# Listing routed tokens by two classes, with spread gathers, a moved weight product and an expert choice in three parts

### What is the reference?

```python
x = x + 0.5 * ffn(layernorm(x))     # x: 4 batches x 512 tokens x 256
x = x + attn(layernorm(x))          # 3 heads, softmax over the query axis
x = x + 0.5 * ffn(layernorm(x))     # same weights as the first

# ffn: 16 experts, 2 chosen per token, and one shared expert; F = 128
scores = sigmoid(x @ gate_w)
_, selected = top_k(scores + expert_bias, 2)
w = scores[selected]; w = w / (w.sum(-1) + 1e-20)
routed = sum over the chosen e of w_e * (silu(x @ G_e) * (x @ U_e)) @ D_e
out = routed + (silu(x @ G_s) * (x @ U_s)) @ D_s

# attn, per head: Q, K, V = x Wq^T, x Wk^T, x Wv^T; w = softmax(Q K^T / 16, axis=query)
out = mean over heads (w V) @ fc_w.T + fc_b
```

### What does the change do?

The front's choice of experts ran in two parts (tiles 0 to 7, 8 to 15), both behind the last of eight subtractions `front_lo`; it now runs in three (0 to 3, 4 to 7, 8 to 15), the first ahead of the last two subtractions. The list has two classes (the first batch, and the rest) in place of four, so VectorE's list instructions are fewer, and several of their tiles move from SBUF to PSUM: the segment ends, the comparison with them in `count_experts`, and `beyond`. TensorE does the shared expert's products of the second batch ahead of the small product that packs the tiles' experts, in place of behind it. ScalarE makes three weight blocks' high parts ahead of the shared expert's first SiLU. In the pipeline of the first FFN the first batch's eight gathers stand on every second step from 30 to 44 (before: 30 to 41), with its combinations and normalisation moved to fit. The sixth fold moves from step 36 into unit 1 of the attention. The rows `LISTED` and the buffers of four classes are dropped from the declarations.

```diff
     EARLY_SHARED = 2
     SPLIT_AT = 8
+    FRONT_CHOICES = ((0, 4), (4, 8), (8, 16))
...
-    FOLD_STEPS = (8, 15, 22, 29, 32, 36)
-    FOLD_LOADS = {8: 1, 10: 2, 17: 3, 24: 4, 30: 5}
-    FOLD_PLACE = (0, 1, 0, 1, 0, 1)
+    FOLD_STEPS = (8, 15, 22, 29, 32)
+    LAST_FOLD = HEADS * 2 - 1
+    FOLD_LOADS = {8: 1, 10: 2, 17: 3, 24: 4, 37: 5}
+    FOLD_PLACE = (0, 1, 0, 1, 0, 0)
     PIECE_STEPS = (3, 10, 17, 24)
     PIECES = 2 * (B - EARLY_SHARED)
     FIRST_TILES = TB * TOPK + E - 1
-    FIRST_GATHERS = {30: 0, 32: 1, 33: 2, 35: 3, 36: 4, 38: 5, 39: 6, 41: 7}
-    FIRST_COMBINES = {33: 0, 36: 1, 39: 2, 42: 3}
-    FIRST_SCALES = {37: 0, 43: 1}
-    FIRST_NORMS = {40: 0, 44: 1}
-    FIRST_TURNS = {41: 0, 45: 1}
-    FIRST_RSTD = 41
-    FIRST_G_STEPS = {47: 0, 48: 1}
-    FIRST_VALUES_STEP = 49
+    SEGMENTS = 2 * E
+    FIRST_GATHERS = {30: 0, 32: 1, 34: 2, 36: 3, 38: 4, 40: 5, 42: 6, 44: 7}
+    FIRST_COMBINES = {32: 0, 36: 1, 40: 2, 44: 3}
+    FIRST_SCALES = {37: 0, 44: 1}
+    FIRST_NORMS = {39: 0, 45: 1}
+    FIRST_TURNS = {40: 0, 46: 1}
+    FIRST_RSTD = 40
+    FIRST_G_STEPS = {48: 0, 49: 1}
+    FIRST_VALUES_STEP = 50
...
-        RANKED = NT + B
+        RANKED = NT + 2
...
+        beyond = bank[SIDE_BANK][:, 0:(NT - TB) * E].rearrange("p (t e) -> p t e", e=E)
...
-        tile_les = [consts[:, 256:256 + E], tile_le[:]]
-        counted = [consts[:, 280:281], tile_expert]
+        class_cum = consts[:, 240:272].rearrange("p (c e) -> p c e", e=E)
+        next_back, seg_first, seg_le = consts[:, 272:288], consts[:, 288:289 + SEGMENTS], consts[:, 336:336 + SEGMENTS]
+        cum_before = lane[:].rearrange("p k t -> p (k t)")
+        class_start, seg_back, seg_step = (tile_at[:, 24:40], ends[:, 0:E], tile_le[:])
         second = tiles_by_expert(2)
...
                 pe.wait_ge(s_sigmoid, n + 1)
-                if r == 0 and b * TB == SPLIT_AT:
-                    pe.wait_ge(s_biased, 1)
+                if r == 0 and b > 0:
+                    pe.wait_ge(s_biased, min(b, 2))
...
             shared_gu(0, 0)
+            shared_gu(0, 1)
             pack_experts()
-            shared_gu(0, 1)
             index_tokens(0)
             shared_y(0, 0)
...
                 side_pieces(u, b, attn_side, ffn_side)
+                if u == 1:
+                    fold(LAST_FOLD)
                 if u > 0:
...
             keep_score(0)
-            shared_silu(0, 0)
             for n in LOADED[8:11]:
                 split_weight(n)
+            shared_silu(0, 0)
             shared_silu(0, 1)
             shared_hi(0, 0)
...
-                    act.wait_ge(s_fold, len(folds))
+                    act.wait_ge(s_fold, LAST_FOLD)
...
             def list_tiles():
                 nonlocal routed
-                dve.wait_ge(s_xn_out, 16 * B)
-                dve.wait_ge(s_pair_t, FRONT_PAIRS)
-                dve.memset(class_cum[:, 0, :], ROUND).then_inc(s_route, 1)
+                dve.memset(cum_before[:, 0:E], ROUND).then_inc(s_route, 1)
                 dve.memset(seg_first[:, 0:1], 0.0).then_inc(s_route, 1)
                 routed += 2
                 dve.wait_ge(s_route, routed)
                 dve.wait_ge(s_rank, 2)
-                cum = class_cum[:].rearrange("p c e -> p (c e)")
-                chained(dve.tensor_scalar(class_cum[:, 1:, :], rank[:, RANKED - 1:NT - 1:-1, :], (P + 1) / 2.0, ROUND,
-                                          ALU.max, ALU.add))
-                dve.tensor_tensor_scan(seg_first[:, 1:], cum[:, E:], cum[:, 0:LISTED], 0.0, ALU.add, ALU.subtract).then_inc(
-                    s_route, 1)
-                dve.tensor_scalar(class_start[:], class_cum[:, 0:B, :], -ROUND, None, ALU.add).then_inc(s_route, 1)
+                dve.tensor_scalar(class_cum, rank[:, RANKED - 1:NT - 1:-1, :], (P + 1) / 2.0, ROUND,
+                                  ALU.max, ALU.add).then_inc(s_route, 1)
+                dve.tensor_scalar(cum_before[:, E:], rank[:, RANKED - 1, :], (P + 1) / 2.0, ROUND, ALU.max,
+                                  ALU.add).then_inc(s_route, 1)
                 routed += 2
                 dve.wait_ge(s_route, routed)
-                dve.tensor_tensor(seg_back[:], class_start[:],
-                                  seg_first[:, 0:LISTED].rearrange("p (c e) -> p c e", e=E), ALU.subtract).then_inc(s_route, 1)
+                dve.tensor_scalar(class_start, class_cum[:, 0], -ROUND, None, ALU.add).then_inc(s_route, 1)
+                dve.tensor_tensor_scan(seg_first[:, 1:], class_cum.rearrange("p c e -> p (c e)"), cum_before, 0.0, ALU.add,
+                                       ALU.subtract).then_inc(s_route, 1)
+                routed += 2
+                dve.wait_ge(s_route, routed - 1)
+                dve.wait_ge(s_score, 1)
+                dve.tensor_tensor(beyond, rank[:, TB:NT, :], class_start.unsqueeze(1).to_broadcast([P, NT - TB, E]),
+                                  ALU.is_ge).then_inc(s_route, 1)
                 routed += 1
-                at, parts = 0, []
-                for c in range(1, B):
-                    n = NT - c * TB
-                    parts.append(beyond[:, at:at + n, :])
-                    at += n
-                    dve.tensor_tensor(parts[-1], rank[:, c * TB:NT, :], class_start[:, c:c + 1, :].to_broadcast([P, n, E]),
-                                      ALU.is_ge).then_inc(s_route, 1)
-                    routed += 1
+                dve.wait_ge(s_route, routed - 1)
+                dve.tensor_scalar(seg_back, seg_first[:, 0:E], -1.0, None, ALU.mult).then_inc(s_route, 1)
+                dve.tensor_tensor(next_back, class_start, seg_first[:, E:SEGMENTS], ALU.subtract).then_inc(s_route, 1)
+                routed += 2
                 dve.wait_ge(s_route, routed)
-                dve.tensor_tensor(seg_step[:], seg_back[:, 1:], seg_back[:, 0:B - 1], ALU.subtract).then_inc(s_route, 1)
-                dve.tensor_tensor(where, rank[:, 0:NT, :], seg_back[:, 0:1, :].to_broadcast([P, NT, E]),
+                dve.tensor_tensor(seg_step, next_back, seg_back, ALU.subtract).then_inc(s_route, 1)
+                dve.tensor_tensor(where, rank[:, 0:NT, :], seg_back.unsqueeze(1).to_broadcast([P, NT, E]),
                                   ALU.subtract).then_inc(s_route, 1)
                 routed += 2
-                dve.wait_ge(s_route, routed)
-                for c in range(1, B):
-                    dve.tensor_tensor(parts[c - 1], parts[c - 1],
-                                      seg_step[:, c - 1:c, :].to_broadcast([P, NT - c * TB, E]), ALU.mult).then_inc(s_route, 1)
-                    routed += 1
-                dve.wait_ge(s_route, routed)
-                for c in range(1, B):
-                    chained(dve.tensor_tensor(where[:, c * TB:], where[:, c * TB:], parts[c - 1], ALU.subtract))
+                dve.wait_ge(s_route, routed - 1)
+                chained(dve.tensor_tensor(beyond, beyond, seg_step.unsqueeze(1).to_broadcast([P, NT - TB, E]), ALU.mult))
+                chained(dve.tensor_tensor(where[:, TB:], where[:, TB:], beyond, ALU.subtract))
 
...
             def count_experts():
-                chained(dve.tensor_scalar(seg_le[:], seg_first[:, 0:LISTED], tile_start, None, ALU.is_le))
-                chained(dve.tensor_tensor(seg_le[:], seg_le[:], expert_step, ALU.mult))
-                dve.tensor_reduce(tile_expert, seg_le[:], AX, ALU.add).then_inc(s_counted, 1)
+                chained(dve.tensor_scalar(seg_le, seg_first[:, 0:SEGMENTS], tile_start, None, ALU.is_le))
+                chained(dve.tensor_tensor(seg_le, seg_le, expert_step, ALU.mult))
+                dve.tensor_reduce(tile_expert, seg_le, AX, ALU.add).then_inc(s_counted, 1)
 
             def pick_tiles():
+                dve.wait_ge(s_xn_out, 16 * B)
+                dve.wait_ge(s_pair_t, FRONT_PAIRS)
                 shape = [P, NT, TOPK, TILE_COLS]
...
             split_weight(2)
-            for n in range(4, FRONT_PAIRS):
-                front_lo(0, n)
-            run(choose(0, 0, SPLIT_AT))
-            run(choose(0, SPLIT_AT, NT))
+            front_lo(0, 4)
+            front_lo(0, 5)
+            run(choose(0, *FRONT_CHOICES[0]))
+            front_lo(0, 6)
+            front_lo(0, 7)
+            for part in FRONT_CHOICES[1:]:
+                run(choose(0, *part))
             list_tiles()
             slots()
             count_experts()
...
                 dve.wait_ge(s_exp, u + 1)
                 dve.reciprocal(row_inv[:, i, :], row_sum[:, i, :]).then_inc(s_inv_sum, 1)
+                if u == 1:
+                    fold_split(LAST_FOLD)
```

More of the change, by code:

```diff
@@ L165, in macaron @@
         with (nc.sbuf_tensor("pick_lane", [P, len(pairs_of), P], F16) as pick_lane,
[L166 to L173, removed]
+              nc.sbuf_tensor("pick_tile", [P, NT, TOPK, TILE_COLS], F16) as pick_tile):
             pass
@@ L277, in macaron @@
         expert_at = top8_at[0:1].rearrange("p t k -> p (t k)").bitcast(I32)[:, 0:AT_LOADS * PER_LOAD]
```

(29 more changed lines are left out.)

### What did one profiled run look like?

One profiled execution on the slowest core, in us unless ns is written; L12 is line 12 of the kernel. 1 busy time (PEld: TensorE's weight loads), 2 busy tenths in 40 slices (PEclk: granted clock), 3 DMA queues, 4 the chain that ended last, 5 costly groups with the idle time before them and its releaser, 6 DMA issues. The chain is left out here.

```text
span 508.0 us, 10176 instructions
## 1 busy us (share of the span) xinstructions
PE 440.3 (87%) x2963; PEld 391.9 (77%) x2963; DVE 346.7 (68%) x1075; ACT 266.5 (52%) x712; POOL 279.3 (55%) x322
## 2 busy tenths in 40 slices
PE   1675589999889899999999999999978879999981
PEld 1343479999778689988888888988867777899971
DVE  6579866556676665467646875676676688777778
ACT  4862546667467444544454444444534554577750
POOL 5274774445772654376443755838748157366660
PEclk9987799999999999999999999999998989999996
DMA  8762246455764210011100111103101457466967
GB/s 293 247 210 81 63 139 195 150 182 166 206 136 99 72 32 1 2 41 43 32 10 21 45 40 45 57 11 121 52 23 67 145 179 249 134 188 193 305 221 254
DMA packets 44468, 60.33 MB, mean 119 GB/s; under 512 B 6080, under 2 KB 36800, under 8 KB 44416
## 3 DMA queue, kind: packets, MB, share of 16 engines
q1 hardware_dynamic: 34688, 37.11, 23.0%
q0 software_dynamic: 7584, 20.98, 14.0%
q10 hardware_dynamic: 2144, 1.60, 1.0%
HBM read 34.75 MB, written 24.91 MB: 117 GB/s over the span
## 5 line engine op out<-in xcount | busy, mean ns | idle before, releaser
L2186 POOL TENSOR_TENSOR e_sp<-raw,e_sp 128x512 fp32r<-128x512 f32 x48 | 62.3, 1297 | 64.5 <-ACT e_sp L1208 63.9
L434 PE MATMUL bank<-v_sp,e_sp 128*128 128x256 f32 x576 | 77.8, 285 | 2.4 <-DVE x_sb L1772 2.0
L434 PEld LDWEIGHTS bank<-v_sp,e_sp 128*128 128x128 f32 x576 | 74.9, 192 | 6.4 <-issue 2.8
L434 PE MATMUL bank<-g_sp,xT 128*128 128x512 f32 x288 | 75.8, 399 | 0.0
L2146 POOL DMA_INDIRECT raw<-xn_dram,gather_at x47 | 46.6, 992 | 31.7 <-PE bank L440 23.3
L1229 ACT ACTIVATE raw<-bank,softmax_row 128x512 f32<-128x512 f32 x48 | 33.2, 691 | 54.4 <-DVE softmax_row L1937 54.0
L2111 POOL DMA_INDIRECT pair_dram<-raw,slot_i x47 | 46.0, 978 | 26.9 <-ACT raw L1095 23.6
L434 PEld LDWEIGHTS bank<-g_sp,xT 128*128 128x128 f32 x288 | 52.2, 191 | 9.6 <-DVE g_sp L1758 0.3
L434 PE MATMUL bank<-w_hi,e_sp 128*128 x188 | 51.6, 297 | 1.1 <-DVE e_sp L1741 0.7
L1741 DVE TENSOR_TENSOR e_sp<-bank,e_sp 128x128 fp32r<-128x128 f32 x94 | 27.2, 289 | 35.1 <-ACT e_sp L1065 34.8
L1937 DVE TENSOR_REDUCE softmax_row<-bank 128x1 f32<-128x512 f32 x48 | 32.9, 686 | 25.0 <-PE bank L434 24.5
(11 more groups left out here) (308 smaller groups left out, 1104.0 us busy)
## 6 DMA issues: line engine op xcount, KB each, us to landing
stage<-slab_dram SPq DMA_DIRECT2D x47, 136.0 KB
y_dram<-stage SPq DMA_DIRECT2D x47, 128.0 KB, 2.6
late_pair<-pair_dram SPq DMA_DIRECT2D x16, 256.0 KB, 4.5
slab_dram<-stage SPq DMA_DIRECT2D x17, 136.0 KB
stage<-in_w_pack SPq DMA_DIRECT2D x6, 384.0 KB, 5.2
stage_more<-in_w_pack SPq DMA_DIRECT2D x6, 384.0 KB, 3.3
x_sb<-in_x SPq DMA_DIRECT2D x4, 512.0 KB, 7.0
xn_dram<-xn_all SPq DMA_DIRECT2D x4, 512.0 KB, 5.0
```

What stands on the lines that cost most here:

```text
L434: m = pe.matmul(dst, lhs[k][l], rhs[k][r], start=(first and k == 0 and i == 0), stop=(last and k == n - 1 and i == 2), skip_group_check=True)
L2186: pool.tensor_tensor(e_sp[:, i, 1, :], e32[:, i, :], e_sp[:, i, 0, :].bitcast(F32), ALU.subtract).then_inc(s_e_lo, 1)
```

### How fast was the old version?

| what | value |
|---|---|
| time, median of 3 runs | 507.49 us (506.5 to 507.61) |
| profiled execution, its own time | 509.23 us |
| span of the profiled execution | 508.0 us |
| busy share: TensorE, VectorE, GpSimd, ScalarE | 87%, 68%, 55%, 52% |
| mean granted TensorE clock | 0.968 |
| TensorE busy from 28 to 36, 36 to 46, 46 to 56, 56 to 65 us | 4.75, 4.29, 6.93, 6.50 us |
| VectorE busy in the same stretches | 7.24, 8.98, 9.97, 5.27 us |
| TensorE busy from 65 to 112, 112 to 120, 120 to 132 us | 45.37, 8.00, 11.22 us |
| TensorE busy from 132 to 145, 145 to 152, 152 to 160, 160 to 172 us | 11.29, 5.50, 7.44, 10.52 us |

### What did the forecast say?

VectorE was taken as the bound where the list is made; the front's terms summed to a first gather about 3.0 us earlier, half a microsecond more possible, against plus 0.3 for the pipeline: 504.5 us, range 502.0 to 507.0.

### What happened to the run time?

Run time went down by 1.0%.

The changed kernel takes 501.69 us (median of 4 runs, 501.02 to 502.45), beside 507.0 us for the kernel before: a ratio of 0.9895, 95% interval 0.9873 to 0.9917, so 5.3 us faster. The forecast was 504.5 us with a range of 502.0 to 507.0: the direction held, the gain was about twice the forecast, and the time lies 0.3 us under the range. On two other chips the same kernel gave ratios of 0.9890 (0.9871 to 0.9910) and 0.9899 (0.9883 to 0.9915).

The account below looks back on a forecast made before the run.

Parts of the forecast that it names:

- the spread of the gathers: In the first FFN's pipeline: smooths TensorE but moves the last combination two steps later; counted as nil.
- the sixth fold's move into the attention: The fold, 1.89 us of TensorE, leaves a stretch with idle time for the attention's start, which also has some: plus 0.3 us.
- the list's shortening: In the front's list, three pairs of instructions become one each, against a few small new ones: minus 0.8 us.
- The count of experts: Behind the list, two VectorE comparisons fall to 0.2 us each with PSUM operands and 32 elements: minus 3.0 us.
- the saving at the first gather: At the first FFN's first gather, about 3.0 us earlier; what VectorE saves there should reach the end almost whole.
- The three-part choice: In the front, fills part of a VectorE gap but repeats fixed costs and delays the last logits: about plus 0.2 us.
- The packing product: Behind the count, the second shared product may end later than the count, so expert numbers may come 0.6 us later.
- less contention: Ahead of the first gather, half a microsecond more gain held possible beyond the summed 3.0 us.
- The pipeline: In the first FFN's pipeline, spread gathers counted nil and the moved fold at the attention's start plus 0.3 us.
- The strongest case on the other side: At the attention's start, late fold, its split and later first-batch chain add 4 us: 508.7 us; chance of slower 0.10.

### Why the prediction had the right sign and half the size

**What failed in the forecast.** Two steps: in the first FFN's pipeline the spread of the gathers was counted as nothing and the sixth fold's move into the attention as a cost of 0.3 us, where the two together gained about 1.1 us; and the list's shortening was put at 0.8 us, where it measured 1.54. The count of experts, the largest term, was right in mechanism and in size. Of the 2.8 us between the forecast of 504.5 us and the 501.69 measured, 0.5 is the yardstick: the kernel before measured 507.0 us beside the changed one, and 507.49 when the forecast was made.

**The main cause of the gain.** The front got shorter by 4.1 us, measured at the first gather of the first FFN (56.91 us before, 52.80 after), and most of that is two small instructions. VectorE's two comparisons that count the experts took 1.62 and 1.75 us, because their operands lay in SBUF while GpSimd subtracted there; in PSUM they take 0.26 and 0.20 us. With GpSimd's work put back beside them they stayed that short; with their operands put back into SBUF as well they took 1.70 and 1.78 us and the kernel 3.1 us more (506.71 for 503.65 us). With the front alone changed the kernel took 503.75 us, 3.8 us under the 507.56 us of the kernel before, where the whole change took 502.67. So the saving at the first gather reached the end almost whole, as the forecast said.

**The count: minus 3.0 us forecast.** From the first comparison to the instruction behind the count it was 3.58 us before (42.35 to 45.93) and is 0.64 after (40.71 to 41.35): minus 2.94. Size, place and GpSimd's timing all changed at once; the runs show that the place is the cause. The Trainium skill, page "SBUF — State Buffer", section "Who interferes with whom", states that "A DVE instruction with two SBUF inputs contends with a GpSimd instruction that reads SBUF", and that the pair of ports the two share is an exclusive lock. The trace agrees: the second comparison, with two SBUF inputs, ended as GpSimd's subtraction ended (45.75 and 45.68 us before).

**The list: minus 0.8 us forecast, minus 1.54 measured. This is the term that was mis-sized in the front.** From its first instruction to the first product with the choices the list took 3.81 us before (36.54 to 40.35) and 2.27 after (36.44 to 38.71). The forecast reckoned with three pairs of instructions becoming one each, which at 0.29 us saves 0.87. They were three groups of three, one for each later batch: nine instructions that held VectorE for 2.42 us, from each pass's start to the next instruction's, became three that hold it for 1.03. The list's other instructions went from six to eight and yet from 1.39 to 1.24 us: the new ones cost almost nothing where none waits for the one ahead, as two that start 0.11 us apart (36.44 and 36.55 us) while they last 0.20 and 0.17.

**The three-part choice: plus 0.2 us forecast, minus 0.1 measured.** The forecast's reason came true: the last logits came later, by 0.67 us (31.84 us for 31.17). They cost nothing, because VectorE had as much in hand: with the first part done in the old gap it waits 0.68 us for them, and it starts the last part at 32.30 us, where before it came to it only at 32.33, behind its own work. The list starts at 36.44 us for 36.54.

**The packing product: plus 0.6 us forecast.** The stretch from the count to the first gather grew from 10.98 to 11.45 us: plus 0.47, of which VectorE waits 0.33 us for this product; in two more executions of the changed kernel the stretch took 11.26 and 11.09 us. The half microsecond that the forecast held possible from less contention does not show: the mask behind the count took 1.78 us for 1.75.

These four sum to minus 4.1 us, where the forecast had minus 3.0. With plus 0.3 for the pipeline that makes 504.8 us from 507.49; the forecast of 504.5 takes in part of that half microsecond.

**The pipeline: plus 0.3 us forecast, and wrong in sign beside the new front.** The forecast counted the spread of the gathers as nil, and charged 0.3 us for a fold that leaves a stretch with idle time for one that has some too. Neither held. TensorE had a hole of 1.48 us at the attention's start, and the fold's 1.89 us cost nothing there: 2.69 us from the first to the second row maximum of the attention's softmax after, 2.70 before. What the steps changed besides is the order at the end of the first FFN: the last stores leave earlier against the attention's first units, the next batch's rows are gathered earlier, and VectorE no longer waits 0.94 us for them. From the first to the third row maximum it is 6.54 us for 7.48; with the gathers spread and the fold left at its old step it is 6.53, so this is the spread's. The fold at its old step then cost some 0.8 us in the first FFN (7.84 us from the 41st to the 44th tile's gather, 6.97 to 7.11 in all executions with the fold moved), and that kernel took 503.25 us on a chip where the front alone took 503.65: the spread needs the fold moved. With only the pipeline's part changed the kernel gained nothing (ratio 1.0011, 0.9996 to 1.0025); in the whole change it is worth about 1.1 us (502.67 for 503.75), with intervals that overlap. Why it pays only beside the short front stays open.

**The strongest case on the other side**, that the late fold would cost the attention's start 4 us, did not come: no such time shows at its start, nor behind it (215.89 us from the third to the last row maximum, 215.97 before).

### What carries over to other kernels?

A VectorE instruction over a few elements that lasts as long as GpSimd's instruction beside it may be a wait, not work: look at its operands' place, or at GpSimd's timing, before cutting elements. Here 32 elements took as long as 64 while they lay in SBUF beside GpSimd's subtractions, and the second comparison took 0.20 us once one of its two inputs was in PSUM. Before a saving is priced, count the instructions that go: the row read for the forecast said x3. On a chain of short instructions count those that wait for the one ahead, not the instructions. Work that leaves a busy pipeline is best judged by the idle time at its new place: look for the hole that the trace shows there, and for the stores or gathers whose turn changes with it.

### What did the runs show of the hardware that was not expected?

The wait of VectorE for GpSimd goes both ways: beside a VectorE mask with two SBUF inputs over 1536 elements, GpSimd's two subtractions took 5.13 us in place of 3.61, and the mask 2.64 in place of 1.78.

A comparison with a scalar over 32 SBUF elements (one tensor input) lasted 1.70 us beside GpSimd's subtractions, about as long as the one with two tensor inputs (1.78); with operands in PSUM it lasted 0.26. The same section of the Trainium skill's page "SBUF — State Buffer" counts such a scalar instruction among those that can take the pair of ports shared with GpSimd; the trace agrees, by the 1.70 us.
